# One table of places for the steps of four batches, and the idle products that TensorE runs before the router

**Profile.** The page is one execution under the profiler, slowest core; times in us unless marked ns, Lnnn a source line. Parts: engine busy times, 40 slices in busy tenths (PEclk is TensorE's granted clock), DMA queues, the critical chain, the costliest instruction groups (busy, mean ns, idle before and its releaser), DMA issues.

```text
span 307.5 us, 7297 instructions
## 1 busy us (share of the span) xinstructions
PE 248.8 (81%) x2672; PEld 138.6 (45%) x2676; DVE 198.2 (64%) x521; ACT 160.5 (52%) x375; POOL 97.1 (32%) x224
## 2 busy tenths in 40 slices
PE   3169676668278896798999999999899987989983
PEld 1025422433125343154545555554544443469983
DVE  4695348853369996577989999579865113625532
ACT  2215473365123866275686778687658722136641
POOL 4101322471115451124335425422421031205544
PEclk9999799977869999599999999999999999899998
DMA  4528212249952067225103120520210100296740
GB/s 109 152 62 237 80 51 87 90 133 306 256 75 90 18 211 229 84 46 125 41 4 91 46 62 15 191 56 24 77 41 8 64 35 2 77 285 192 203 116 11
DMA packets 30112, 31.39 MB, mean 102 GB/s; under 512 B 5428, under 2 KB 25067, under 8 KB 30077
## 3 DMA queue, kind: packets, MB, share of 16 engines
q1 hardware_dynamic: 19693, 19.43, 23.5%
q10 hardware_dynamic: 9520, 9.90, 9.9%
q0 software_dynamic: 864, 1.59, 1.5%
HBM read 15.80 MB, written 15.42 MB: 102 GB/s over the span
## 4 chain that ended last, share of the span: by engine, by line
PE 37%; DVE 22%; DMA 12%; POOL 7%; issue 7%; ACT 7%; SPq 6%; POOLq 0%; DVEq 0%
DMA qs<-q_parts 8%; DVE nmx L1501 7%; PE psB L602 6%; PE psC L602 6%; PE psA L602 5%; PE psG L602 5%; PE psD L607 3%; PE psX L607 3%; PE psG L607 2%; DMA k_parts<-k1p 2%; POOL rstd L1725 2%; ACT pT L1178 2%; SPq L499 2%; SPq L458 1%; DMA pT<-row_dram 1%
## 5 line engine op out<-in xcount | busy, mean ns | idle before, releaser
L1501 DVE TENSOR_REDUCE nmx<-psB 128x1 f32<-128x512 f32 x128 | 82.6, 678 | 23.9 <-PE psB L602 23.3
L1178 ACT ACTIVATE pT<-psA 128x512 f32<-128x512 f32 x128 | 70.8, 598 | 14.6 <-PE psA L602 13.5
L602 PE MATMUL psB<-ks,qs 112*128 112x512 bf16 x128 | 46.8, 396 | 14.4 <-DMA qs<-q_parts 12.1
L602 PE MATMUL psA<-qs,ks 115*128 115x256 bf16 x256 | 44.7, 276 | 2.8 <-DMA qs<-nmT 1.6
L602 PEld LDWEIGHTS psA<-qs,ks 115*128 115x128 bf16 x256 | 21.0, 98 | 22.8 <-ACT pT L1178 8.3
L602 PE MATMUL psC<-pT,v_live 128*32 128x256 f32 x512 | 30.9, 382 | 0.3 <-ACT ou L1186 0.3
L602 PEld LDWEIGHTS psB<-ks,qs 112*128 112x128 bf16 x128 | 11.3, 97 | 36.2 <-DMA qs<-q_parts 14.7
L1931 POOL DMA_INDIRECT out_rows<-pT x15 | 14.7, 983 | 25.2 <-DVE pT L1614 23.7
L602 PEld LDWEIGHTS psC<-pT,v_live 128*32 128x32 f32 x512 | 15.5, 110 | 12.5 <-issue 3.6
L602 PE MATMUL psG<-k1p,onesb 128*128 128x512 bf16 x68 | 18.8, 406 | 0.3 <-issue 0.2
L1220 ACT ACTIVATE pT<-psA,b_tiles 128x128 f32<-128x128 f32 x32 | 9.1, 368 | 17.2 <-PE psA L602 17.2
(11 more groups left out here) (225 smaller groups left out, 474.7 us busy)
## 6 DMA issues: line engine op xcount, KB each, us to landing
row_dram<-blank ACTq DMA_DIRECT2D x13, 650.0 KB, 5.0
ks<-k_parts SPq DMA_DIRECT2D x16, 192.0 KB, 3.2
w1s<-in_L_ffn_W SPq DMA_DIRECT2D x11, 256.0 KB, 3.0
pT<-row_dram SPq DMA_DIRECT2D x15, 130.0 KB, 2.8
k_parts<-k1p SPq DMA_DIRECT2D x4, 384.0 KB, 2.6
qs<-q_parts SPq DMA_DIRECT2D x16, 96.0 KB, 3.4
k_parts<-k1p SPq DMA_DIRECT2D x4, 256.0 KB, 3.1
w1s<-in_L_ffn_W ACTq DMA_DIRECT2D x4, 256.0 KB, 3.1
```

Source lines behind the costliest of these rows:

```text
L602: return nc.tensor.matmul(o, l, r, start=start, stop=stop, **k)
L1178: nc.scalar.activation(pT[:, o:o + 512], psA[:, (i % 2) * 512:(i % 2) * 512 + 512], ACT.Exp).then_inc(*probs.step(b, f"e{g}_{i}"))
L1501: nc.vector.tensor_reduce(nmx[:, col:col + 1], psB[:, (i % 2) * 512:(i % 2) * 512 + 512], AX_X, ALU.max, negate=True).then_inc(*maxima.ste ...
```

**Timings so far.**

| what | value |
|---|---|
| time, median of 3 runs | 310.56 us (310.35 to 311.12) |
| span of the profiled execution | 307.5 us |
| busy: PE / DVE / ACT / POOL | 248.8 / 198.2 / 160.5 / 97.1 us |
| chain that ended last: PE / DVE / DMA / ACT / POOL | 37% / 22% / 12% / 7% / 7% |
| of it the loads of Q (`qs<-q_parts`) / of K's stores | 8% / 2% |
| 60 to 86 us: PE and DVE busy, DMA share | 14.62 and 11.39 of 26 us, 0.73 |
| 125 to 160 us: PE and DVE busy | 33.61 and 28.91 of 35 us |
| 271 to 285 us: PE busy | 13.12 of 14 us |
| 285 to 307.5 us: PE busy | 16.52 of 22.5 us |

**Task.**

```python
x = x + tanh(g_xattn[0]) * L0_xattn(layernorm(x), ctx)     # 1 head of 128
x = x + tanh(g_ffn[0])   * L0_ffn(layernorm(x))            # blockwise FP4, silu gate, width 352
x = x + tanh(g_xattn[1]) * L1_xattn(layernorm(x), ctx)     # 16 heads of 8, then W1, relu, W2
x = x + tanh(g_ffn[1])   * L1_ffn(layernorm(x))
# L1_ffn: the expert of a row is the argmax of x @ Wr over 8 experts
#   out = p_max * (gelu(x @ W1[e] + b1[e]) @ W2[e] + b2[e])     W1 128x512, W2 512x128
```

**Modification.** Three things are changed. The table of places is new for every step. In the last batch the idle products ahead of `dT` (10), `logit` (1) and `rank` (4) are gone, and the run of 22 idle products behind `rank` is now 36. `v0` waits for the context's transposed copy itself, and each load of a group waits for the batch's stores itself, since the new table no longer has one order in which that is implied.

```diff
 PLACES = {            # (place in batch 0, 1, 2, 3, step); a part of the 167 steps
...
-    (15, 64, 169, 536, "k1_store")
+    (26, 48, 252, 497, "k1_store")
-    (23, 106, 226, 489, "k1_last")
+    (15, 52, 226, 443, "k1_last")
-    (1, 32, 87, 148, "ctxT")
+    (1, 27, 75, 144, "ctxT")
-    (35, 168, 304, 531, "q1_store")
+    (100, 179, 412, 556, "q1_store")
-    (70, 134, 270, 392, "hq_sub0")
+    (62, 116, 253, 376, "hq_sub0")
-    (120, 222, 331, 554, "load0")     (147, 245, 400, 602, "load1")
+    (126, 228, 413, 561, "load0")     (154, 282, 431, 584, "load1")
-    (126, 243, 404, 618, "load2")     (150, 269, 461, 645, "load3")
+    (147, 342, 485, 603, "load2")     (132, 383, 495, 616, "load3")
-    (163, 267, 418, 613, "n_move0")   (166, 281, 494, 640, "n_move1")
+    (157, 343, 475, 606, "n_move0")   (169, 410, 548, 624, "n_move1")
-    (369, 509, 614, 653, "d_ln")
+    (401, 537, 642, 664, "d_ln")
-    (377, 521, 619, 658, "dT")        (440, 538, 644, 665, "gate")
+    (390, 499, 619, 656, "dT")        (440, 558, 647, 663, "gate")
...
             def load_group(g):
                 def f(b):
-                    if g == 0:
-                        sp.wait_ge(kp_stored, 48 * (b + 1))
+                    sp.wait_ge(kp_stored, 48 * (b + 1))
                     if b:
                         sp.wait_ge(*scoresT.after(b - 1, f"e{g}_7"))
                     load_parts(sp, b, ks, k_parts, g, LK)
-                    if g == 0:
-                        sp.wait_ge(qp_stored, 48 * (b + 1))
+                    sp.wait_ge(qp_stored, 48 * (b + 1))
                     load_parts(sp, b, qs, q_parts, g, LQ)
...
-        BUSY = {"oT0": 1, "oT1": 2, "outT": 2, "w1": 1, "w2": 3, "dT": 10, "logit": 1, "rank": 4}
+        BUSY = {"oT0": 1, "oT1": 2, "outT": 2, "w1": 1, "w2": 3}
...
                     if name == "v1":
                         pe.wait_ge(*kv_act.after(b, "k1a"))
-                    elif b:
-                        pe.wait_ge(*kv_act.after(b - 1, "v1"))
+                    else:
+                        pe.wait_ge(*aact.after(b, "ctxT"))
+                        if b:
+                            pe.wait_ge(*kv_act.after(b - 1, "v1"))
...
             pe.wait_ge(ew_loaded, 16)
-            keep_busy(22)
+            keep_busy(36)
             pe.wait_ge(plan_dve, PLAN)
             experts = {0: tile_expert(pe, 0), 1: tile_expert(pe, 1)}
             keep_busy(18)
```

More of the change, by code:

```diff
@@ L58 @@
     "A": [
[L59 to L62, removed]
[5 rows of a table removed]
-        (34, 84, 154, 285, "b_stat"), (37, 90, 149, 288, "b_ln"), (40, 99, 200, 294, "xq_amax"),
-        (42, 102, 205, 305, "xq_inv"), (43, 103, 213, 314, "xq_exp"), (44, 104, 215, 318, "xq_magic"),
-        (45, 105, 216, 320, "xq_add"), (49, 107, 219, 330, "xq_sub"), (50, 100, 228, 351, "xqT"),
[7 rows of a table removed]
-        (89, 183, 319, 447, "c_stat"), (94, 189, 329, 451, "c_ln"), (96, 197, 335, 457, "cT"),
[33 rows of a table removed]
[L112 to L116, removed]
+        (1, 27, 75, 144, "ctxT"), (2, 30, 80, 152, "k0"), (5, 34, 76, 141, "a_stat"), (3, 31, 81, 153, "a_ln"),
[7 rows of a table added]
+        (33, 79, 150, 272, "b_stat"), (28, 86, 170, 283, "b_ln"), (37, 92, 168, 292, "xq_amax"),
+        (38, 93, 176, 297, "xq_inv"), (39, 94, 185, 302, "xq_exp"), (40, 95, 189, 306, "xq_magic"),
+        (43, 96, 194, 309, "xq_add"), (44, 97, 197, 315, "xq_sub"), (42, 90, 202, 329, "xqT"),
[7 rows of a table added]
+        (84, 165, 300, 434, "c_stat"), (87, 180, 308, 442, "c_ln"), (88, 184, 316, 454, "cT"),
[33 rows of a table added]
+        (369, 488, 610, 654, "w2"), (372, 525, 625, 655, "d_stat"), (401, 537, 642, 664, "d_ln"),
+        (390, 499, 619, 656, "dT"), (398, 526, 626, 657, "logit"), (399, 527, 627, 658, "equal"),
+        (408, 528, 628, 659, "prefer"), (422, 529, 644, 660, "first"), (423, 530, 645, 661, "choose"),
+        (439, 557, 646, 662, "route"), (440, 558, 647, 663, "gate"), (441, 559, 648, 665, "rank"),
+        (504, 562, 641, 667, "dest"),],
 }
```

**After the run.** Change in run time: -4.6%.

The kernel after takes 295.38 us (median of 4 runs, 293.74 to 296.77), the kernel before 310.46 us in the same series (307.48 to 311.12); the ratio is 0.9535, 95% interval 0.9473 to 0.9597. The profiled execution spans 294.9 us, before 307.5 us. Ratios here leave disturbed runs out, so they are not always the ratio of the medians beside them.

A forecast was written before the change was run, and what follows sets the result against it. The prediction saw no single engine as the bound, but the strict order of each engine's shares. About 4 us from the K and Q loads and 2 us from the router's turn gave 310.6 - 4 - 2 = 304.5; expected 304 us, range 297 to 310.5.

The forecast's parts named there:

- The loads of K and Q: SyncE's loads of stacked K and Q for batches 0 and 1, held behind stores; about 4 us counted as gain.
- the 8.7 us of late loads: Lateness of the first loads of batch 0 (4.0 us) and batch 1 (4.7 us) in SyncE's queue; about 4 us counted.
- DVE and PE work that was there anyway: Work that scores and exponentials run into after earlier loads; the reason to count only about 4 of 8.7 us.
- batch 1's first load: Load at 118.37 us though Q's store was issued by 113.6 us; with nothing between, 4.7 us earlier.
- The first load: Batch 0's first load at 79.76 us, behind another batch's K store taken up at 75.78 us; 4.0 us earlier.
- The order on GpSimd: Risk: another batch's K parts finished before batch 0's FP4 output could hold engines; about 314 us, slower chance 0.16.
- The router: Last batch: transposed rows copied late, behind idle products and the layernorm; the new order takes both away, 2.5 us.
- the tail: Row and weight loads and tiles behind the router: SyncE's chain starts 2.5 us earlier, counted as about 2 us.
- SyncE's chain of row loads: Row and weight loads, last row load issued at 294.42 us before; the chain starts 2.5 us earlier.
- its idle time behind 285 us: PE's idle time near the end, in which it catches up although the first tile starts no earlier; about 2 us gained.

**Why the prediction was wrong.**

The forecast was 304 us with a range of 297 to 310.5; 295.38 us lies below it. The direction was right, two terms were mis-sized. (Its sum, 310.6 - 4 - 2, is 304.6 us, not 304.5.)

**The loads of K and Q: about 4 us were counted; the stretch in which they held TensorE became 7.4 us shorter.** This is the main cause of the outcome: SyncE, which works its queue strictly in order, no longer takes the loads up behind late stores and moves, and the engines make what its stores wait for in time. From the first to the fourth output of a group of heads the kernel takes 30.9 us instead of 38.3. With SyncE's new order alone it takes 30.4 us, with the other engines' new order alone 40.6 us.

The step that failed was to count only about 4 of the 8.7 us of late loads, since what follows them would run "into DVE and PE work that was there anyway". TensorE stood idle for 5.4 us of this stretch before and, once fed, for 0.1 us after: the time was won, not lost to other work. The forecast also put at nothing what a wait leaves behind. After standing 1.6 us for a move and 2.3 us for a load, TensorE ran from 124 to 130 us at a granted clock of 0.50. With SyncE's new order alone the same 388 products kept a clock of 1.00 and were busy 30.14 us instead of 32.88: 2.7 of the 7.9 us won there are the clock, 5.1 us the waits. And it priced batch 1's first load only, not those that SyncE took up behind the move at 135.01 us. One of these loads moved alone, with the first still late, shortened the stretch by 0.6 us (37.7).

**The first load: 4.0 us were priced, 4.5 us came, by luck.** The price was the store that stood in front of batch 0's first load. The start to the first output did become 4.5 us shorter, but with SyncE's new order alone it did not shrink (113.0 us, before 112.6), and with the other engines' new order alone it did (107.9 us), although batch 0's scores then started as late as before (85.83 and 85.92 us). Four traces with the engines' new order average 107.2 us there, four with their old one 111.7; single traces of like programs differ by up to 3.3 us. The gain lies between the scores and batch 0's first move of maxima: it is issued at 91.4 to 93.8 us in the four traces with the new order, at 95.3 to 98.6 us in the other four.

**The order on GpSimd was named as the risk and was a part of the gain.** The forecast feared that finishing another batch's K parts early would hold GpSimd. For one such part, the last of the last batch's K, the runs show the opposite. With SyncE's new order alone the kernel took 305.2 us, since SyncE then waits at that batch's K store for a part that GpSimd makes late; that part made earlier brought 299.85 us, and made late in the kernel after it cost 5.1 us (300.48 us).

**The router: right; the tail, from the last group's output to the end: 2 us were counted, 0.4 came.** From the start of the last batch's residual to the first scatter it is 5.93 us instead of 8.40, the 2.5 us forecast, and SyncE's last row load came 2.7 us earlier behind the residual. The step that failed was that SyncE's chain of row loads sets the end, with TensorE catching up in its idle time behind 285 us. Of that idle time, 6.0 us, 5.0 us lay behind TensorE's last products, where there is nothing to catch up (before):

```profile
301.47 1.06 PE L602 MATMUL psC<-w2e,pT 128*128 x8
```

What sets the end is the first tile's start. In the three traces with the idle products, whose results nothing reads, moved behind the ranks, SyncE's last row load comes 37.0 to 37.3 us behind the residual, while the first tile's products start 15.8, 17.5 and 18.4 us behind it (before 17.0), and the end follows them by 34.2 to 34.3 us each time (before 36.0). Ahead of that tile the 54 idle products took 11.81, 13.50 and 14.39 us, by how many of them ran at half the clock. So the tail was 57.2, 58.9 and 59.8 us in these traces, before 60.2 (59.5 to 59.8 in the three others with the old idle products and the old order of the router): the 0.4 us of the measured pair is the least of the three. With the idle products put back the kernel took 294.85 us: moving them neither helped nor hurt by an amount that the times show.

The forecast's sum thus becomes 4.5 for the first stretch, 7.4 for the second, 0.4 for the tail and 0.3 for the rest: 12.6 us, the difference of the two spans. The medians differ by 15.1 us; runs of the kernel before spread from 303.53 to 313.68 us, and what of the 2.5 us between is more than this spread stays open. So does which of the other engines' new places carries the first stretch.

**What to carry to other kernels.**

Where an engine or a queue works in order, look for what stands in front of a transfer, not only at the transfer: the wait shows at the engine that needs the data, the cause is an older entry that was late. Price such late loads by the idle time of the busiest consumer in that stretch, summed over all of them, and look at its granted clock behind the waits too, since the slow products there belong to the price. Expect that removing one load alone gives little, as the next entry in line then holds. An order that is good for the queue can lose everything again where one producer is late, so change both together and compare kernels mark by mark, not by their total times alone: a term that comes out at the forecast size can still have another cause.

**What the runs showed of the hardware.**

A wait of TensorE cost more than its length, three times. Before, TensorE stood 1.58 us and 2.26 us and then had a granted clock of 0.50 from 124 to 130 us. With SyncE's new order alone it stood 4.06 us and had 0.50 from 192 to 198 us; with the K part made late in the kernel after it stood 5.45 us and had 0.50 from 184 to 188 us. Beside traces with the same products and without the wait, the products of the stretch were busy 2.7, 2.6 and 2.4 us longer (388, 191 and 189 products).

After the ranks, TensorE's idle products began at half its clock in the kernel after: their weight loads start 0.43 us apart from 246.11 us to 250.81 us, the mean granted clock from the residual to the first tile was 0.81, and 54 of them took 14.39 us. In the kernel after with 15 such products put back between the router's steps, the 22 behind the ranks took 4.91 us, 0.22 us each, at a granted clock of 1.00. These are the 1.2 and the 2.4 GHz level. "TensorE: Matmul & The Clock Gate" of the Trainium skill, section "Wait — 56ns, not 53.3ns?", gives 426.7 and 215.7 ns for back-to-back products of 512 columns, and the trace agrees.

Where the idle products stand does not settle the clock. In two other traces with the moved products the 54 took 13.50 us (granted clock 0.90 up to the first tile) and 11.81 us (1.00). Of the five traces with 15 of them between the router's steps, four show 1.00 up to the first tile and one, the kernel before, 0.90: there the weight loads behind the ranks start 0.43 us apart from 260.78 to 263.34 us. What decides it stays open.

A load that waits for a store to DRAM can follow it by very different times: after, batch 0's Q half was issued 4.6 us behind the last issue of Q's store (73.90 to 78.51 us), batch 1's 1.3 us behind it (109.63 to 110.95 us). With SyncE's new order alone batch 0's came 6.8 us behind it (75.47 to 82.30 us).
